# Gated cross-attention with a routed feed-forward layer: x also handed in turned, query weights centred on the chip, the norm's scales spread over the partitions through memory, and the scaling done on POOL

### Which function is being tuned?

```python
# x (4,1024,256), ctx (4,64,256), 16 heads of 16, 8 experts of 256 -> 1024 -> 256, all float32
h  = layernorm(x)                                  # no affine part: (x - mean) / sqrt(var + eps)
q, k, v = h @ Wq.T + bq, ctx @ Wk.T + bk, ctx @ Wv.T + bv
p  = softmax(where(mask == 0, -1e9, q k / 4))      # per head, 1024 x 64 per batch
x  = x + tanh(g_xattn) * ((p v) @ Wo.T + bo)
h  = layernorm(x)
route = sigmoid(h @ Wr + br)                       # 8 experts, the best one takes the token
y  = gelu(h @ W1[e]) @ W2[e] * max(route)
x  = x + tanh(g_ffn) * y
```

### What was edited?

x comes in a second time, turned (`xT`, 256 x 4096), prepared on the host. The mean is no longer subtracted from x; instead the column mean of the query weights is subtracted from them once, at the start, with two more products and one VectorE operation. For each block the four scales per partition go to a tensor in memory and come back as one row of 512, spread over all 128 partitions; POOL multiplies the turned x by them. ScalarE's two passes and the copies to `xnT`, and TensorE's transposes of x, are gone. The orders of SyncE's, ScalarE's and TensorE's rounds change too.

```diff
-def build(nc, x, ctxT, ...
+def build(nc, x, xT, ctxT, ...
+    rstd_d = nc.dram_tensor("rstd_d", (NBLK, BLK), f32, kind="Internal").ap()
+    xT_v = xT.rearrange("(c p) (k n) -> k p c n", p=P, n=BLK)
...
+                def load_turned(n):
+                    wait(sp, s["xnT_ready"], HC * (n.k - 1))
+                    sp.dma_start(xc[n.h][:], xT_v[n.k]).then_inc(xT_in[n.h], 16)
+
+                def spread_scales(n):
+
+                    sp.wait_ge(s["rstd_ready"], n.k + 1)
+                    sp.dma_start(rstd_d[n.k].rearrange("(p t) -> p t", p=P), rs[:]).then_inc(s["rstd_out"], 16)
+                    sp.wait_ge(s["rstd_out"], 16 * (n.k + 1))
+                    wait(sp, s["xnT_ready"], HC * (n.k - 1))
+                    sp.dma_start(rows[n.h][:], rstd_d[n.k:n.k + 1, :].partition_broadcast(P)).then_inc(rstd_in[n.h], 16)
...
                 def step(n, a, b, c, d):          # SyncE
+                    if c is not None:
+                        load_rows(c)
+                    if n is not None and n.k > 0:
+                        load_masks(n)
                     if n is not None and n.k + 1 < NBLK:
                         load_x(Blk(n.k + 1))
+                        load_turned(Blk(n.k + 1))
                     if n is not None and n.k > 0:
-                        load_masks(n)
-                    if c is not None:
-                        load_rows(c)
+                        spread_scales(n)
...
                 const("wv_in", bv_b, bv.partition_broadcast(P))
+                load_turned(Blk(0))
                 load_masks(Blk(0))
+                spread_scales(Blk(0))
                 weights("wo_in", wo_t, WoT)
...
                 def norm1_scales(n):               # POOL
-                    wait(pool, s["stat_ready"], T * (n.k + 1))
-                    wait(pool, s["x_centred"], T * n.k)
-                    pool.tensor_scalar(nm[:], mv[:, :, 0], -1.0, None, ALU.mult).then_inc(s["negated"], 1)
-                    wait(pool, s["xn_ready"], T * n.k)
+                    wait(pool, s["rstd_out"], 16 * n.k)
                     rstd(n, mv, ve, rs[:], s["stat_ready"], s["rstd_ready"], s["eps1"])
+
+                def scale_x(n):
+                    pool.wait_ge(rstd_in[n.h], 16 * (n.m + 1))
+                    pool.wait_ge(xT_in[n.h], 16 * (n.m + 1))
+                    wait(pool, s["q_done"], HC * n.k)
+                    for c in range(HC):
+                        pool.tensor_tensor(xnT[:, c, :].rearrange("p (t q) -> p t q", t=T), xc[n.h][:, c, :].rearrange("p (t q) -> p t q", t=T),
+                                           rows[n.h][:].rearrange("p (q t) -> p t q", t=T), ALU.mult).then_inc(s["xnT_ready"], 1)
...
                     if a is not None and a.h == 0:
                         batch_keys(a)
+                    if n is not None:
+                        scale_x(n)
...
-                def norm1(n):                      # ScalarE: two passes over x, then the copies of the turned x
-                    ...
-                def xn_copy(a, c):
-                    ...
+                    dve.wait_ge(s["setup_pe"], 3)
+                    su.add(dve.tensor_tensor(wq[:], wq[:], O[0][:, 0:H].unsqueeze(1).broadcast_to([P, HC, H]), ALU.subtract))
...
+                pe.wait_ge(s["wq_in"], 32)         # TensorE, once
+                pe.wait_ge(s["setup_dve"], 3)
+                for c in range(HC):
+                    mm = pe.matmul(O[0][:, 0:H], mean_w[:], wq[:, c, :], start=(c == 0), stop=(c == HC - 1))
+                mm.then_inc(s["setup_pe"], 1)
...
                     if b is not None:              # TensorE, end of a round
-                        values(b, 1)
+                        contexts(b, 1)
+                    if a is not None:
+                        token_scores(a, 3)
+                    if b is not None:
+                        denominators(b, 1)
+                    if a is not None:
+                        turn_maxima(a)
                     if c is not None:
                         logits(c)
-                    if a is not None:
-                        token_scores(a, 3)
-                    if n is not None:
-                        turn_x(n, 0)
-                    if a is not None:
-                        turn_maxima(a)
-                    if n is not None:
-                        turn_x(n, 1)
```

More of the change, by code:

```diff
@@ L111 @@
 assert sum(tile_halves(k) == 1 for k in range(NT)) == SINGLES
-POOL_CONST, TAB_CONST, KEYS_DVE, QUERIES_DVE, VALUES_DVE, SETUP_DVE = 21, 9, 6, 10, 20, 25
+POOL_CONST, TAB_CONST, KEYS_DVE, QUERIES_DVE, VALUES_DVE, SETUP_DVE = 21, 9, 6, 11, 21, 26
 class Chain:
@@ L136, in end, with build @@
         assert self.n == self.per, (self.n, self.per)
-def build(nc, x, ctxT, mask, maskT, g_xattn, g_ffn, WqT, bq, WkT, bk, WvT, bv, WoT, bo, Wr, br, W1, W2, out):
+def build(nc, x, xT, ctxT, mask, maskT, g_xattn, g_ffn, WqT, bq, WkT, bk, WvT, bv, WoT, bo, Wr, br, W1, W2, out):
     f32, f32r, bf16, i32 = mybir.dt.float32, mybir.dt.float32r, mybir.dt.bfloat16, mybir.dt.int32
@@ L234, in build @@
         rs = sb("rs", [P, T], f32, A)
-        nm = sb("nm", [P, T], f32, A)
-        xn = sb("xn", [P, T, H], f32, A)
+        xc = [sb(f"xc{i}", [P, HC, BLK], f32, A) for i in range(2)]
+        rows = [sb(f"rows{i}", [P, BLK], f32, A) for i in range(2)]
         xnT = sb("xnT", [P, HC, BLK], f32, A)
@@ L302, in build @@
             "pool_const", "tab_const", "setup_dve", "setup_act", "setup_pe",
-            "tmask_ready", "kmask_ready", "xb_done", "rstd_ready", "x_centred", "negated", "rstd2_ready", "k_ready", "v_ready",
-            "stat_ready", "xn_ready", "xT_done", "xnT_ready", "q_done", "rows_in0", "rows_in1", "rows_in2", "den_ready", "zT_done", "q_hi", "q_ready",
+            "tmask_ready", "kmask_ready", "xb_done", "rstd_ready", "rstd_out", "rstd_in0", "rstd_in1", "xT_in0", "xT_in1", "rstd2_ready", "k_ready", "v_ready",
+            "stat_ready", "xnT_ready", "q_done", "rows_in0", "rows_in1", "rows_in2", "den_ready", "zT_done", "q_hi", "q_ready",
             "tok_scored", "max_done", "mxT_done", "mx_ready",
@@ L318, in build @@
         m_in = [s["m_in0"], s["m_in1"]]
+        xT_in, rstd_in = [s["xT_in0"], s["xT_in1"]], [s["rstd_in0"], s["rstd_in1"]]
         scat = [s["scat0"], s["scat1"]]
@@ L401, in load_x @@
                 def load_x(n):
-                    wait(sp, s["xn_ready"], T * (n.k - 1))
+                    wait(sp, s["stat_ready"], T * (n.k - 1))
                     sp.dma_start(xt[n.h][:], x_v[n.k]).then_inc(x_in[n.h], 16)
+                def load_turned(n):
[7 more added lines that the diff above has]
+                    sp.dma_start(rows[n.h][:], rstd_d[n.k:n.k + 1, :].partition_broadcast(P)).then_inc(rstd_in[n.h], 16)
                 def load_masks(n):
@@ L753, in gates @@
                     act.activation(tgt[:], tg[:], ACT.Tanh).then_inc(s["setup_act"], 1)
-                def norm1(n):
[L757 to L766, removed]
-                def xn_copy(a, c):
-                    act.wait_ge(s["xT_done"], HC * a.k + c + 1)
-                    wait(act, s["q_done"], HC * a.k)
-                    act.copy(xnT[:, c, :], X[c][:]).then_inc(s["xnT_ready"], 1)
                 def q_hi(a):
@@ L843, in step @@
                         route_exp(d)
-                    if n is not None:
-                        norm1(n)
                     if b is not None:
@@ L853, in step @@
                         sums(b, 1)
+                    if a is not None:
+                        maxima(a)
                     if c is not None:
                         logits_copy(c)
-                    if n is not None:
-                        xn_copy(n, 0)
-                    if a is not None:
-                        maxima(a)
-                    if n is not None:
-                        xn_copy(n, 1)
                 run_blocks(step)
@@ L999, in value_setup @@
                     for n in range(2):
-                        dve.wait_ge(s["setup_pe"], 3 + n)
+                        dve.wait_ge(s["setup_pe"], 4 + n)
                         su.add(dve.tensor_tensor(v[:, 2 * n:2 * n + 2, :], SC[n][:].rearrange("p (b c) -> p b c", b=2),
@@ L1011, in last_setup @@
                     dve.wait_ge(s["setup_act"], 1)
-                    dve.wait_ge(s["setup_pe"], 5)
+                    dve.wait_ge(s["setup_pe"], 6)
                     su.add(dve.tensor_tensor(wr_c[:, :, 0:E], wr_sb[:], O[1][:, 0:E].unsqueeze(1).broadcast_to([P, HC, E]),
@@ L1032, in x_moments @@
                         wait(dve, lnc.sem, lnc.base + T)
-                        wait(dve, s["negated"], n.k)
                         wait(dve, s["eps1"], n.k)
@@ L1436, in product, with queries @@
                     return mm
-                def turn_x(a, c):
+                def queries(a):
+                    if a.k == 0:
+                        pe.wait_ge(s["setup_dve"], QUERIES_DVE)
+                    pe.wait_ge(s["xnT_ready"], HC * (a.k + 1))
```

(7 more changed lines are left out.)

### What did one profiled run look like?

How to read it: one execution, slowest core, us unless ns; L and a number is a source line. 1 busy time by engine, 2 the same in 40 slices (tenths; PEclk the granted TensorE clock), 3 DMA queues, 4 the chain that set the end, 5 groups by cost and what they waited for, 6 DMA issues and landing times.

```text
span 485.7 us, 8604 instructions
## 1 busy us (share of the span) xinstructions
PE 443.4 (91%) x3022; PEld 345.9 (71%) x3022; DVE 370.5 (76%) x696; ACT 296.1 (61%) x467; POOL 194.1 (40%) x199
## 2 busy tenths in 40 slices
PE   4898999998999898979999899999999999999991
PEld 3444555554555554558888899999989999999991
DVE  3867979899998989696732788868787797779860
ACT  4446656564747442255424878777877787777850
POOL 6493334273736463261741254222241422313331
PEclk9999999999999998689999999999999999999996
DMA  6356030403112023572566874967759758597400
GB/s 186 118 170 203 1 108 1 121 34 120 55 66 67 11 78 110 166 271 82 168 212 200 277 249 146 305 208 253 257 162 356 227 174 282 187 315 243 148 15 11
DMA packets 56331, 77.25 MB, mean 159 GB/s; under 512 B 9163, under 2 KB 47180, under 8 KB 56289
## 3 DMA queue, kind: packets, MB, share of 16 engines
q1 hardware_dynamic: 52272, 65.51, 42.1%
q0 software_dynamic: 4016, 11.20, 6.6%
HBM read 65.50 MB, written 11.77 MB: 159 GB/s over the span
## 4 chain that ended last, share of the span: by engine, by line
PE 73%; DVE 15%; ACT 6%; issue 3%; DMA 1%; SPq 0%; POOL 0%; ACTq 0%; DVEq 0%; POOLq 0%
PE O L1775 13%; PE S L1740 7%; PE T L1740 7%; PE S L1546 6%; PE X L1435 5%; DVE smax L1049 5%; PE S L1753 4%; DVE w_l L1335 3%; PE O L1435 3%; PE O L1687 3%; PE S L1479 3%; PE O L1529 2%; ACT w_h L910 2%; PE O L1531 2%; PE T L1509 2%
## 5 line engine op out<-in xcount | busy, mean ns | idle before, releaser
L735 POOL DMA_INDIRECT out<-o,o_idx x33 | 63.2, 1915 | 143.5 <-DVE o L1371 109.3
L1775 PE MATMUL O<-w_h,h_h 128*128 128x256 f32 x264 | 77.5, 293 | 1.8 <-DVE h_l L1357 1.8
L1775 PE MATMUL O<-w_l,h_h 128*128 128x256 f32 x264 | 74.6, 282 | 0.0
L1775 PE MATMUL O<-w_h,h_l 128*128 128x256 f32 x264 | 74.6, 282 | 0.0
L1340 DVE TENSOR_TENSOR w_l<-w_raw,w_h 128x2048 fp32r<-128x2048 f32 x20 | 45.8, 2290 | 12.0 <-ACT w_h L915 11.9
L1059 DVE RECIPROCAL rden<-den 128x512 f32<-128x512 f32 x16 | 53.6, 3347 | 0.9
L1775 PEld LDWEIGHTS O<-w_h,h_h 128*128 128x128 f32 x264 | 50.4, 191 | 2.5 <-issue 2.0
L1335 DVE TENSOR_TENSOR w_l<-w_raw,w_h 128x2048 fp32r<-128x2048 f32 (+1 forms) x21 | 45.7, 2182 | 8.1 <-ACT w_h L910 8.1
L1775 PEld LDWEIGHTS O<-w_l,h_h 128*128 128x128 f32 x264 | 50.5, 191 | 0.3
L1775 PEld LDWEIGHTS O<-w_h,h_l 128*128 128x128 f32 x264 | 50.3, 191 | 0.0
L1049 DVE TENSOR_REDUCE smax<-S 128x8 f32<-128x512 f32 x64 | 41.2, 685 | 11.6 <-PE S L1481 11.3
(11 more groups left out here) (259 smaller groups left out, 1182.1 us busy)
## 6 DMA issues: line engine op xcount, KB each, us to landing
w_raw<-W SPq DMA_DIRECT2D x46, 1024.0 KB, 7.3
g<-bins SPq DMA_DIRECT2D x16, 260.0 KB, 2.7
xt<-x SPq DMA_DIRECT2D x8, 512.0 KB, 3.6
pay<-x SPq DMA_DIRECT2D x8, 512.0 KB, 5.0
bins<-padding POOLq DMA_DIRECT2D x2, 1170.0 KB, 8.0
mi<-mask SPq DMA_DIRECT2D x8, 128.0 KB, 3.8
miT<-maskT SPq DMA_DIRECT2D x8, 128.0 KB, 4.7
g<-bins SPq DMA_DIRECT2D x7, 130.0 KB, 7.7
```

The lines of the kernel that those rows point to most:

```text
L735: pool.indirect_dma_start(out=out_rows, out_offset=bass.IndirectOffsetOnAxis(ap=o_idx[b.h][:, t:t + 1], axis=0), in_=o_sb[b.h][:, t, :], i ...
L1775: mm = pe.matmul(O[t][:, 0:H], hh[b.h][:, f, z], ww[b.h][:, f, :], start=(f == 0 and n == 0), stop=(f == FC - 1 and n == 2))
```

### How long did it take before?

| | |
|---|---|
| median of 3 executions | 485.94 us (485.9 to 487.42) |
| the profiled execution's own time | 487.43 us |
| its span | 485.7 us |
| TensorE busy | 443.4 us, 91% |
| VectorE busy | 370.5 us, 76% |
| ScalarE busy | 296.1 us, 61% |
| POOL busy | 194.1 us, 40% |

### Faster or slower?

Change in run time: +4.2%.

The changed kernel takes 506.5 us (median of 4 runs, 504.0 to 506.97) against 485.92 us before (4 runs, 485.87 to 487.42): a ratio of 1.0423, 95% interval 1.0377 to 1.0469, so about 20.6 us slower. The profiled execution has a span of 504.5 us.

A forecast was written before the change was run, and what follows sets the result against it. It took one ring through TensorE, VectorE and ScalarE's copy of the turned maxima, about 24 us a round, as the bound. 485.9 + 2 (start) - 1 (later rounds) = 486.9 us; predicted 486.8 us, range 483.2 to 489.8.

The forecast's parts named there:

- The side with the largest chance: Whole kernel: slower by over 0.3%, chance 0.40, against 0.36 for within 0.3% and 0.24 for faster by over 0.3%.
- the price of the new path to the queries: Scales stored, loaded spread, then multiplied on POOL: +2 us at the start, a net of about -1 us in later rounds.
- The sum itself: Whole kernel: 485.9 + 2 - 1 = 486.9 us, while the stated prediction was 486.8 us.
- The start pays 2 us: First block: queries, today at 16.17 us, wait for store, spreading load (some 3 us each) and 2.4 us of POOL: +2 us.
- the forecast's late case: First block: queries start near 19 us where the queue is full, instead of at 17.4 us.
- Nothing later: After the start: nothing later absorbs the 2 us lost there.
- A net of about -1 us in the later rounds: Seven rounds after the start: three lose 0.25 us each, the others gain 0.45 us each.
- the wait of the queries: Every other round: POOL has x ready near 121.5, queries start at 121.26 today; three rounds lose 0.25 us.
- The transposes in front of the key scores give 0.35 us a round: TensorE, 118.09 to 118.69: removing the second four transposes lets the next product start earlier than 119.27, 0.35 us a round.
- the gain side of the sum: Steady rounds: 0.35 us from removed transposes plus perhaps 0.1 us from earlier scoring; at most 3 us over seven rounds.

### Why was the prediction wrong?

It forecast 486.8 us (483.2 to 489.8), with 0.40 for slower, and the kernel took 506.5. The side with the largest chance was right and the size was not. The step that failed is the price of the new path to the queries: +2 us once at the start, and a net of -1 us after it, where the runs show 7.0 us in the first block, 6.8 us in the next two and 7.7 us in the rest of the first part. (The sum itself gives 486.9.)

**The main cause.** Before, a block's normalized and turned x came from ScalarE and TensorE, through no transfer but the load of x. In the changed kernel the queries wait for a series: the scales, a store, a load that spreads them, and 3 us of POOL. In the first blocks nothing hid the series, and in the later rounds the POOL part stood where it delayed the queries and VectorE. With the store and load left out and the scales taken as 1 the kernel took 498.1 us. With the products cut to four columns it took 494.4 us. With both it took 488.4 us, against 485.9 to 486.1 before: the two hold 18.1 of the 20.6 us lost. Each alone gives back 8.4 and 12.1 us, more in sum than both together, so the loss cannot be split between them to the microsecond.

**"The start pays 2 us"** was mis-sized: the first block lost 7.0 us. The 2 KB store took 5.04 us behind the loads of weights and masks, not 3, the spreading load 3.6, and the products 3.0 us, not 2.4, so the queries started at 20.56 us, while 19 was the forecast's late case. That is 4.4 us after the 16.17 of before. The other 2.6 us are an effect that was missing: TensorE, idle for 4.78 us, got a clock of 0.50 and took 6.26 us for queries that take 3.69. A second effect was missing and ran beside the first: SyncE works through its list in order and waited for the store, so x of block 1 went out at 17.01 instead of 9.95, and its statistics stand ahead of the queries' low part in VectorE's list. In the changed kernel they ended at 25.06, just when the first half of the queries was copied (25.04), so they added nothing; with the products cut to four columns they were what held, and 5.1 us stayed lost although the queries started at 16.70. With the products and block 2's scales moved ahead in POOL's list the first block's maxima were turned 6.4 us late; with block 0's trip and SyncE's wait for it taken out as well, 0.3 us late.

**"Nothing later" than the first block** was the worst gap: only block 0's trip was put in the sum. Block 1's trip did not hold its own queries, which ran at 39.08 on an x that was ready at 36.67, but POOL waited 3.5 us for it and did its products ahead of the setup work. The second block lost 2.0 us, as its queries, still at a low clock (0.60 and 0.72), took 5.55 us. The third block lost 4.8 us. Its scales came at 48.7 us, where they had been ready at 36.0, behind 6.3 us of key expansion, and the store and load after them took 10.7 us, beside 2.3 MB of padding; the queries waited 2.15 us and took 5.53. Without any trip the third block's maxima were turned 3.1 us later than before; in the changed kernel, 13.8 us.

**"A net of about -1 us in the later rounds"** failed in its sign: 7.7 us were lost from the third block to the last, read by the start of the turned maxima in each round. The forecast rightly saw that the products come behind the second norm's power and the key copies, and priced only the wait of the queries (0.25 us; by the starts of the queries after the turned maxima it is 4.45 instead of 3.61 us, so 0.84 in three of the five rounds, or 2.5 us, with products of 3.0 us and not 2.4). It left out that VectorE's operations take longer beside a POOL operation. The products overlap `ctxn`, whose mean grew from 0.72 to 1.14 us, and they push POOL's next addition onto VectorE's routing, where a 0.18 us operation took 2.31 us in one round. With the same products ahead of the second norm's scale, both operations were short again (0.69 and 0.25 us), and 1.4 us were lost in place of 7.7; the whole kernel took 503.6 us, only 2.9 less than the changed one. Three more kernels with the products there lost 1.2 to 1.5 us in these rounds, and two more without the move 6.1 and 7.3. How the 6.2 us divide between the queries' wait and VectorE's delays was not separated. The Trainium skill, "SBUF — State Buffer", section "SBUF: two separate sides", says that VectorE and GpSimd share a pair of ports as an exclusive lock, that an operation of VectorE with two SBUF inputs takes part in it against a GpSimd operation that reads SBUF, and that the one which comes second is blocked for the whole instruction. The trace agrees: the 2.31 us operation ended at 148.55, POOL's addition at 148.50.

**"The transposes in front of the key scores give 0.35 us a round"** was wrong. The kernel without transposes, trip and full products keeps a gap of 0.41 us there (119.89 to 120.30). The kernel before has 0.39 us there in a round with key copies (118.88 to 119.27) and 0.04 us in the next (142.73 + 0.58 = 143.31 to 143.35), though both have the transposes. The transposes had ended at 118.69, before the maxima were copied at 118.88, so they could not be what the product waited for; the end of the last key copy on POOL, 119.06, was in the forecast's own rows and was not compared. The code has the key scores wait for these copies, and their first product starts 0.21 us after the last one before (119.06 to 119.27) and 0.20 us after it in the kernel without trip and full products (120.10 to 120.30). So the gain side of the sum was empty: taking 34.5 us of ScalarE and the transposes away gave no net gain. That kernel's rounds after the third block are together as long as those before, within 0.5 us.

**Right** were that none of the removed work stood in the chain, that the start pays and that nothing absorbs it, and that the products come late behind the key copies.

What stays open: 2.3 us between the kernel without trip and full products and the one before (ratio 1.0062, from 1.0029 to 1.0094). The last marker of the former is 1.2 us late. It has the centring, the new orders and 4.2 MB more to load, and none of these was tried alone. And the trip cannot be cured by moving one piece: with the products and block 2's scales moved ahead on POOL (497.8 us) the third block lost 2.0 us instead of 4.8, and the second 5.2 instead of 2.0, as TensorE then waited 3.56 us for key copies that the move had put behind block 1's trip and products.

### What carries over to other kernels?

Price a path by its series, not by the busy time it frees: a store, a load and an operation of a third engine in front of TensorE cost their sum where there is no slack, as in the first block here, and TensorE's slower clock after the wait comes on top. Take the landing time of a small transfer from a stretch with the same traffic (for the 2 KB here 1.4 to 2.3 us in the later rounds and 2.4 to 6.6 us beside bulk), and look at what stands behind it in the list of the engine that waits for it. When work moves to POOL, look in VectorE's timeline at what will run at that moment, and try other places for the same work: here the place was worth 6 us in five rounds, by the markers. Then look at what the move puts behind it: the key copies went behind a trip, and the second block lost 3 us more.

### What did the runs show of the hardware?

- The landing time of a 2 KB store was long beside heavy traffic: 1.4 us from 91.9 us on, where the DMA engines' share is 0.06, 2.1 us at a share of 0.10 (65.6 to 67.7 us), 2.4 us at a share of 0.50 (26.6 to 29.0 us), 5.04 us at a share of 0.59 (8.7 to 13.7 us), 5.5 us at 0.74 (48.7 to 54.2 us). Traffic is not all of it: the store at 146.2 took 2.3 us at a share of 0.03.
- Another issuing engine gave the trip no way past the bulk: issued from ScalarE it took 13.5 us, from SyncE 8.7 us. SyncE was then free to send more, and the DMA engines' share from 8.7 to 13.7 us was 0.90 against 0.59. The Trainium skill, "DMA: Bandwidth & Descriptors", section "Issuing engines are not separate DMA queues", says that transfers started by the scalar, sync or gpsimd engine all run on the same 16 DMA engines and interleave; this run agrees, as the trip gained nothing.
- POOL's product of 128x512 took 1.53 us, more than half of its 128x1024 addition (2.41 us) and more than its 128x512 key expansion (1.07 us). It reads one operand with a stride of four elements; whether that is the reason was not tried.
- Waits of TensorE cost through its clock too: in the changed kernel the queries behind waits of 4.78 and 2.15 us ran mostly at a granted clock of 0.50 (1.2 GHz) and took 6.26 and 5.53 us instead of 3.69, so 2.6 and 1.8 us on top. The second block's queries had no wait in front and took 5.55 us: TensorE had been busy for 3.48 of the 5 us from 30 to 35 us, and the granted clock was 0.60 in the next 5 us and 0.72 in the 5 after.
